# Two 32-expert stages: routing factors spread by DMA instead of a matmul, and gate and up issued eight steps ahead of down

**Profiler page.** The page is one execution under the profiler, slowest core; times in us unless marked ns, Lnnn a source line. Parts: engine busy times, 40 slices in busy tenths (PEclk is TensorE's granted clock), DMA queues, the critical chain, the costliest instruction groups (busy, mean ns, idle before and its releaser), DMA issues. The chain is left out here.

```text
span 2270.7 us, 27033 instructions
## 1 busy us (share of the span) xinstructions
PE 1872.5 (82%) x9294; PEld 997.4 (44%) x9295; DVE 1036.5 (46%) x2415; ACT 762.6 (34%) x1102; POOL 158.6 (7%) x245
## 2 busy tenths in 40 slices
PE   7687976499999899799679988996669963988998
PEld 2325653143343555444344445554423332555554
DVE  5743338467763333400450044445723355664444
ACT  5351312045555123222131211111368843531111
POOL 0103020000000111200100010001000010010000
PEclk9797987589999699899889979998679985579999
DMA  3413111200100211000000000000011001100000
GB/s 88 143 38 135 35 32 42 78 22 25 41 23 1 117 37 36 11 0 0 0 1 0 0 11 11 17 14 7 27 61 40 14 9 58 74 11 8 17 14 29
DMA packets 46563, 75.41 MB, mean 33 GB/s; under 512 B 6019, under 2 KB 35971, under 8 KB 44039
## 3 DMA queue, kind: packets, MB, share of 16 engines
q1 hardware_dynamic: 44384, 69.94, 9.2%
q0 software_dynamic: 2048, 4.20, 0.6%
q10 hardware_dynamic: 39, 0.07, 0.0%
HBM read 53.09 MB, written 14.61 MB: 30 GB/s over the span
## 5 line engine op out<-in xcount | busy, mean ns | idle before, releaser
L898 PE MATMUL psum<-f_h,w 128*128 128x512 f32 (+1 forms) x512 | 223.4, 594 | 8.6 <-ACT f_h L869 6.2
L1560 DVE TENSOR_REDUCE a_most<-psum 128x1 f32<-128x512 f32 (+3 forms) x304 | 189.5, 660 | 89.0 <-PE psum L1412 75.3
L1532 ACT ACTIVATE a_probs<-psum 128x1024 f32<-128x1024 f32 (+2 forms) x160 | 143.5, 937 | 181.6 <-PE psum L1439 132.8
L2065 ACT ACTIVATE t_silu<-psum 128x512 f32<-128x512 f32 x136 | 81.0, 597 | 344.9 <-PE psum L2131 320.8
L2253 DVE TENSOR_TENSOR t_prod<-t_silu,psum 128x512 f32<-128x512 f32 x128 | 88.1, 688 | 220.9 <-PE psum L2133 220.9
L2142 PEld LDWEIGHTS psum<-t_slot,t_hid 128*128 128x128 f32 x1088 | 145.0, 196 | 55.7 <-issue 34.4
L2142 PE MATMUL psum<-t_slot,t_hid 128*128 128x128 f32 x1088 | 149.0, 281 | 13.5 <-DVE t_hid L2257 7.4
L1409 PE MATMUL psum<-a_ks,a_qs 72*128 72x512 bf16 (+3 forms) x384 | 123.9, 358 | 42.3 <-DMA a_ks<-scratch_k 27.2
L898 PEld LDWEIGHTS psum<-f_h,w 128*128 128x128 f32 x512 | 96.0, 190 | 131.7 <-issue 118.9
L1532 ACT ACTIVATE ga_probs<-psum 128x1024 f32<-128x1024 f32 (+2 forms) x160 | 138.0, 952 | 35.3 <-PE psum L1436 35.3
L2131 PE MATMUL psum<-xnT,t_slot 128*128 128x512 f32 x256 | 134.1, 606 | 15.4 <-PE psum L2142 15.4
(11 more groups left out here) (356 smaller groups left out, 2987.2 us busy)
## 6 DMA issues: line engine op xcount, KB each, us to landing
m_experts<-experts_dram SPq DMA_DIRECT2D x14, 768.0 KB, 10.6
t_slot<-experts_dram SPq DMA_DIRECT2D x34, 192.0 KB, 2.4
c_halves<-xnT SPq DMA_DIRECT2D x48, 128.0 KB, 2.3
a_qs<-scratch_q SPq DMA_DIRECT2D x24, 192.0 KB
a_ks<-scratch_k SPq DMA_DIRECT2D x24, 192.0 KB
ga_qs<-scratch_q SPq DMA_DIRECT2D x24, 192.0 KB
la_qs<-scratch_q SPq DMA_DIRECT2D x24, 192.0 KB
m_rows<-sorted_x SPq DMA_DIRECT2D x46, 64.0 KB, 1.9
```

Source lines behind the costliest of these rows:

```text
L898: ins = pe.matmul(core.psum[:, HID[n % 2], :], w(name, i * HT + j), src, start=(i == 0), stop=(i == HT - 1))
L1532: act.activation(probs[:, (n * BLOCKS + b) % PROBS, h0:h0 + heads, 0:wide], src, ACT.Exp, scale=SCALE).then_inc(probs_ready, 1)
L1560: v.tensor_reduce(most[:, h0:h0 + heads, at], src, AX.X, ALU.max).then_inc(max_read, 1)
L2065: act.activation(silu[:, buf, :], core.psum[:, bank, :], ACT.Silu).then_inc(silu_ready, 1)
```

**Timings so far.**

| | before |
|---|---|
| median of three executions | 2243.6 us (2243.53 to 2262.2) |
| profiled execution, its own time | 2272.53 us |
| its span in the trace | 2270.7 us |
| mean granted TensorE clock | 0.874 |
| TensorE busy / VectorE busy / ScalarE busy | 1872.5 / 1036.5 / 762.6 us |
| first 32-expert stage: start to loop, loop | 1327.2 to 1373.2, 1373.2 to 1573.0 us |
| second 32-expert stage: start to loop, loop | 2021.0 to 2063.0, 2063.0 to 2262.8 us |

**Reference program.**

```python
def _L3_ffn_ref(x, Wg, W1, W2, W3, Ws1, Ws2, Ws3):
    ...
    scores = jax.nn.softmax(xf @ Wg, axis=-1)
    weights, indices = jax.lax.top_k(scores, TOP_K)
    ...
    for e in range(E):
        pos = jnp.nonzero(pair_expert == e, size=C, fill_value=P)[0]
        ...
        out = swiglu(xg, W1[e], W2[e], W3[e]) * w[:, None]
        y = y.at[tok].add(out)
    z = swiglu(xf, Ws1, Ws2, Ws3)
    return (y + z).reshape(B, S, D)
...
x = x + 0.5 * _L3_ffn_ref(_layernorm(x, axis=-1), ...)
x = x + _L3_attn_ref(_layernorm(x, axis=-1), ...)
x = x + 0.5 * _L3_ffn_ref(_layernorm(x, axis=-1), ...)
```

**Modification.** The factors are no longer split and spread by a matmul. They are transposed, copied to SBUF, stored to DRAM as 32 rows of 2048, and for each pair two DMAs read one row each into 64 partitions (three buffers of 2048 columns by 128 partitions). VectorE's second multiplication reads them from SBUF. The gate and up matmuls have two banks each, the loop is unrolled, and in its steady part step n's gate and up follow the down product of step n - 8. The first 12 steps (four shared, eight of the experts) run ahead of the factors: for those ScalarE copies the up product out of PSUM and GpSimd multiplies. There are five buffers of expert weights instead of two, and ten of products. In the queue of SyncE the factors of a pair stand ahead of the weights of a later one. The ranks of the routing come from two matmuls with one VectorE operation fewer.

```diff
-    def __init__(self, core, ctx, tag, x_in=None):
+    def __init__(self, core, ctx, tag, x_in=None, banks=BANKS):
         self.k = core
+        self.banks = banks
...
-def top4_stage(core, w5, w5_in, masks, select, select_in, dram_experts, tag):
+def top4_stage(core, w5, w5_in, dram_experts, dram_factor, tag):
     nc = core.nc
     E, TOP, CAPACITY = 32, 4, 4 * N * 4 // 32
     PAIRS = E // 2
...
+    HALF = P // 2
+    STEPS = NC + PAIRS * NC
+    EARLY = 3 * NC
+    LAG = EARLY - NC
+    SLOTS, FACTORS, PRODS, HIDS = 5, 3, LAG + 2, 2
+    LOGITS, RANKS, TOTALS, TURNED = 3, 3, 2, 2
+    def g_bank(n):
+        return 4 + 2 * (n % 2)
+    def u_bank(n):
+        return 5 + 2 * (n % 2)
+    def pair_of(n):
+        return n // NC - 1
...
-        split = core.sb(ctx, tag + "split", [P, NT, P // E, E], BF16)
-        parts = core.sb(ctx, tag + "parts", [PARTS * E, N], BF16)
-        slot = [core.sb(ctx, f"{tag}slot{s}", [P, 3, P]) for s in range(SLOTS + 1)]
+        before = core.sb(ctx, tag + "before", [P, P])
+        turned = core.sb(ctx, tag + "turned", [P, NC, P])
+        spread = core.sb(ctx, tag + "spread", [P, FACTORS, N])
+        shared = core.sb(ctx, tag + "shared", [P, 3, P])
+        slot = core.sb(ctx, tag + "slot", [P, SLOTS, 3, P])
         silu = core.sb(ctx, tag + "silu", [P, 2, CH])
-        prod = core.sb(ctx, tag + "prod", [P, 2, CH])
-        hid = core.sb(ctx, tag + "hid", [P, 2, CH])
+        upper = core.sb(ctx, tag + "upper", [P, 2, CH])
+        prod = core.sb(ctx, tag + "prod", [P, PRODS, CH])
+        hid = core.sb(ctx, tag + "hid", [P, HIDS, CH])
...
+        def prod_done(eng, n):
+            if n < EARLY:
+                eng.wait_ge(early_ready, n + 1)
+            else:
+                eng.wait_ge(prod_ready, n - EARLY + 1)
         @block.gpsimd
         def _(g):
+            ln.pool(g)
             g.memset(inside[:, :, :], 1.0).then_inc(set_up, 1)
             g.memset(inside_t[:, :, :], 1.0).then_inc(set_up, 1)
             g.wait_ge(set_up, 2)
             g.memset(inside[:, :, 0:1], 0.0).then_inc(set_up, 1)
             g.memset(inside_t[:, :, 0:1], 0.0).then_inc(set_up, 1)
-            g.memset(split[:, :, PARTS:P // E, :], 0.0).then_inc(set_up, 1)
-            ln.pool(g)
+            for n in range(EARLY):
+                g.wait_ge(silu_ready, n + 1)
+                g.wait_ge(upper_ready, n + 1)
+                if n >= PRODS:
+                    g.wait_ge(down_pe, n - PRODS + 1)
+                g.tensor_tensor(prod[:, n % PRODS, :], silu[:, n % 2, :], upper[:, n % 2, :], ALU.mult).then_inc(early_ready, 1)
         @block.sync
         def _(sp):
...
+            def weights(pair):
+                if pair >= SLOTS:
+                    sp.wait_ge(down_pe, (pair - SLOTS + 2) * NC)
+                sp.dma_start(slot[:, pair % SLOTS, :, :], dram_experts[pair]).then_inc(slot_in[pair % SLOTS], 16)
+            def factors(pair):
+                if pair >= FACTORS:
+                    sp.wait_ge(hid_ready, (pair - FACTORS + 1) * NC)
+                for e in range(2):
+                    row = dram_factor[2 * pair + e:2 * pair + e + 1, :].broadcast_to([HALF, N])
+                    sp.dma_start(spread[e * HALF:(e + 1) * HALF, pair % FACTORS, :], row).then_inc(spread_in[pair % FACTORS], 16)
+            sp.dma_start(shared[:, :, :], dram_experts[PAIRS]).then_inc(shared_in, 16)
+            for pair in range(SLOTS):
+                weights(pair)
+            sp.wait_ge(turn_copied, 1)
+            for t in range(TPC):
+                rows = dram_factor.rearrange("e (c t q) -> t e c q", t=TPC, q=P)[t]
+                sp.dma_start(rows, turned[t * E:(t + 1) * E, :, :]).then_inc(factor_stored, 16)
+            sp.wait_ge(factor_stored, TPC * 16)
+            for pair in range(FACTORS):
+                factors(pair)
+            for pair in range(PAIRS):
+                if pair + FACTORS < PAIRS:
+                    factors(pair + FACTORS)
+                if pair + SLOTS < PAIRS:
+                    weights(pair + SLOTS)
         @block.scalar
         def _(act):
-            for c in range(NC):
+            def evacuate(n):
+                act.wait_ge(gate_pe, n + 1)
+                if n >= 2:
+                    prod_done(act, n - 2)
+                act.activation(silu[:, n % 2, :], core.psum[:, g_bank(n), :], ACT.Silu).then_inc(silu_ready, 1)
+                if n < EARLY:
+                    act.wait_ge(up_pe, n + 1)
+                    act.activation(upper[:, n % 2, :], core.psum[:, u_bank(n), :], ACT.Copy).then_inc(upper_ready, 1)
+            ln.scalar(act, 0)
+            ln.scalar(act, 1)
+            for c in range(2, NC):
+                evacuate(c - 2)
                 ln.scalar(act, c)
+            evacuate(2)
             act.wait_ge(shifted, 1)
             act.activation(prob[:, :, :], logit[:, :, :], ACT.Exp).then_inc(exps, 1)
...
+            for n in range(3, EARLY - 2):
+                evacuate(n)
+            act.wait_ge(turn_pe, 1)
+            act.activation(turned[:, :, :].rearrange("p c q -> p (c q)"), core.psum[:, TURNED, :], ACT.Copy).then_inc(turn_copied, 1)
+            for n in range(EARLY - 2, STEPS):
+                evacuate(n)
...
+            def ranks():
...
+                pe.matmul(core.psum[:, TOTALS, :], core.c("ones"), picks, start=True, stop=True)
+                pe.matmul(core.psum[:, RANKS, :], before[:, :], picks, start=True, stop=True).then_inc(ranks_pe, 1)
...
+            def turn():
+                pe.wait_ge(factor_ready, 1)
+                pe.wait_ge(ranks_read, 1)
+                for c in range(NC):
+                    ins = pe.transpose(core.psum[:, TURNED, c * P:(c + 1) * P], factor[:, TPC * c:TPC * (c + 1), :].rearrange("p t e -> p (t e)"), core.c("ident"))
+                ins.then_inc(turn_pe, 1)
...
+            def up(n):
+                c, pair = n % NC, pair_of(n)
+                sl = shared[:, :, :] if pair < 0 else slot[:, pair % SLOTS, :, :]
+                if n == 0:
+                    pe.wait_ge(shared_in, 16)
+                elif c == 0:
+                    pe.wait_ge(slot_in[pair % SLOTS], 16 * (pair // SLOTS + 1))
                 xc = core.xnT[:, c * CH:(c + 1) * CH]
...
+                if n >= 2:
+                    pe.wait_ge(silu_ready, n - 1)
+                pe.matmul(core.psum[:, g_bank(n), :], sl[:, 0, :], xc, start=True, stop=True).then_inc(gate_pe, 1)
+                if 2 <= n < EARLY + 2:
+                    pe.wait_ge(upper_ready, n - 1)
+                elif n >= EARLY + 2:
+                    pe.wait_ge(prod_ready, n - 2 - EARLY + 1)
+                pe.matmul(core.psum[:, u_bank(n), :], sl[:, 1, :], xc, start=True, stop=True).then_inc(up_pe, 1)
+            def down(n):
+                c, pair = n % NC, pair_of(n)
+                if pair < 0:
+                    pe.wait_ge(early_ready, n + 1)
+                    left, weights = prod[:, n % PRODS, :], shared[:, 2, :]
+                else:
+                    pe.wait_ge(hid_ready, n - NC + 1)
+                    left, weights = hid[:, n % HIDS, :], slot[:, pair % SLOTS, 2, :]
                 for t in range(TPC):
-                    ins = pe.matmul(core.psum[:, c, t * P:(t + 1) * P], hid[:, buf, t * P:(t + 1) * P], sl[:, 2, :],
-                                    start=first and t == 0, stop=False, skip_group_check=True)
+                    ins = pe.matmul(core.psum[:, c, t * P:(t + 1) * P], left[:, t * P:(t + 1) * P], weights,
+                                    start=pair < 0 and t == 0, stop=False, skip_group_check=True)
                 ins.then_inc(down_pe, 1)
...
+            ln.tensor(pe, 0)
+            ln.tensor(pe, 1)
+            logits(0)
+            up(0)
+            ln.tensor(pe, 2)
+            logits(1)
+            up(1)
+            ln.tensor(pe, 3)
+            logits(2)
+            up(2)
+            logits(3)
+            for n in (3, 4, 5):
+                up(n)
+            pe.wait_ge(ln.xnT_ready, NC)
+            down(0)
+            up(6)
             ranks()
-            shared_down(1)
-            shared_up(3)
+            down(1)
+            for n in (7, 8, 9):
+                up(n)
             turn()
...
+            up(10)
+            pe.wait_ge(turn_copied, 1)
+            down(2)
+            down(3)
+            up(11)
+            for n in range(EARLY, STEPS):
+                down(n - LAG)
+                up(n)
+            for n in range(STEPS - LAG, STEPS):
+                down(n)
...
+            def weigh(n):
+                pair, c = pair_of(n), n % NC
+                if c == 0:
+                    v.wait_ge(spread_in[pair % FACTORS], 32 * (pair // FACTORS + 1))
+                prod_done(v, n)
+                if n >= NC + HIDS:
+                    v.wait_ge(down_pe, n - HIDS + 1)
+                v.tensor_tensor(hid[:, n % HIDS, :], prod[:, n % PRODS, :], spread[:, pair % FACTORS, c * CH:(c + 1) * CH], ALU.mult).then_inc(hid_ready, 1)
```

(151 more changed lines are left out.)

**After the run.** Run time went down by 3.4%.

| | before | after |
|---|---|---|
| median | 2249.62 us (2243.53 to 2262.2) | 2173.13 us (2163.45 to 2189.57) |
| ratio after / before | | 0.9656, 95% interval 0.9611 to 0.9701 |
| span of the profiled execution | 2270.7 us | 2168.6 us |
| first 32-expert stage | 246.5 us | 210.9 us |
| second 32-expert stage | 243.0 us | 212.3 us |

The account below looks back on a forecast made before the run. TensorE was taken to set the end in both 32-expert stages. Per stage 34 us off the loop's work plus 14 from early steps less 8 for the new chain gave 40, 80 in all: 2164 us, range 2142 to 2196.

Parts of the forecast that it names:

- a step is TensorE's own work, and falls from 2.82 to 2.59 us without the factor matmul: Steady expert steps: nothing waits on TensorE; removing the factor matmul saves 64 x 0.23 = 15 us per stage.
- 19 us per stage go at the ends of the loop's iterations: Expert loop: 64 steps would be 180.5 us but it lasts 199.8; unrolling with downs eight steps behind saves 19 us.
- the last down product's wait for its input: Eight iteration ends of the expert loop: the last down waits for its own product, part of the 19 us.
- the empty banks: Start of each loop iteration: the next iteration starts from empty banks, part of the 19 us per stage.
- eight gate and up pairs ahead of the factors save 14 us per stage: Stretch ahead of the loop: TensorE is busy 22.8 of 31.3 us, so 8 x 1.7 = 14 us of work fits there.
- the new chain of transpose, store and load costs 8 us per stage: Before the first weighed product: store and load about 9 us, half hidden, plus lost clock and ScalarE's waits; 8 us off.
- The strongest way to the other side: Expert steps: slow spread reads make 16 pairs take 226 us against 199.8, ending near 2296 us; slower by over 1% 0.06.

**Why the prediction was right.**

The direction, the mechanism and the time held (2173 us measured, 2164 forecast), and the cause is that TensorE had been the limit of both 32-expert stages: what the change took from its order of work came off the end. With only the loop written out in the kernel before, its stages took 34.5 us less; with the factor matmul's cost put back into the kernel after, 26.7 us came back. The stages got 66.2 us shorter in the trace, of a measured 76.5 us (67 to 88 by the interval). The other 10 us aren't shown to be the change's: untouched stretches of the program differ by as much from one execution to the next. So it is in part luck that the whole came within 4 us of the 80 forecast: by the stages the forecast was 14 us too high, with terms that were off both ways. Point by point:

- That a step is TensorE's own work, and falls from 2.82 to 2.59 us without the factor matmul: right. The step is 2.61 us. With an idle matmul of the same shape put back it is 2.83, and the two stages together grow by 26.7 us; the forecast had 30 for this term.
- That 19 us per stage go at the ends of the loop's iterations: right in size, 38 forecast for both stages and 34.5 measured when only the loop was written out and the waits for TensorE's own matmuls were taken away in the kernel before. The account of it was in part another. Of 2.1 us that an iteration lost, 0.63 is the last down product's wait for its input, as forecast. But 0.45 us went in the middle, where TensorE waited for its own down product in order to free the weights, and 1.03 us between the last down product and the next gate, with such a wait and the loop's turn. With eight steps of 2.83 us this makes 24.7 of the 24.8 us of an iteration (the loop's 198.2 us, from 1373.2 to 1571.4, divided by 8), so next to nothing is left for the empty banks that the forecast named. Nor do single banks cost anything in steady steps: written out with single banks, each step takes 2.83 us.
- That eight gate and up pairs ahead of the factors save 14 us per stage: mis-sized, by the stages of the traces. Holding them back until the factors were there cost 8.3 us per stage on average, 16.7 in all (by the medians, with their spread, 28). The term took the early steps as free, but they share the routing's time: GpSimd's products stretch three routing operations of VectorE from 0.69 us to 1.6, where one was stretched without the early steps, and TensorE, at work on early steps, begins to transpose the factors at 1342.28, 2.8 us after VectorE had them (1339.51), where it is 0.05 us without early steps. So they arrive 51.9 us after the stage's start instead of 47.6.
- That the new chain of transpose, store and load costs 8 us per stage: a little low against no wait at all, and too high against the old chain, whose end the forecast put at nothing. With the first three pairs' factors read from the program's input at the start of the stage, without a wait, the stages were 10.2 us shorter on average. From the store's issue to the first weighing it is 11.3 us (1343.59 to 1354.85), not 9: the store takes 4.1 us to the issue of the reads, and the first pair's 1 MB 7.2 us, with the reads of three pairs on their way at once. 7.5 us of this is an idle TensorE, and the first step behind it takes 4.7 us (1355.60 to 1360.32) instead of 2.6, at a granted clock of 0.56. But the three-way split of the factors and the small matmuls that turned them went away with the change: with the early steps held back, the first gate of the experts started only 1.5 and 5.1 us later in the two stages than in the kernel before.
- The strongest way to the other side, spread reads too slow for the steps (14 us for a pair's 1 MB against 10.4 us of steps): it did not happen. Over the 56 steady steps the DMA engines were 52% busy at 117 GB/s, and no step but the first of a stage waited for factors.

The terms do not add up exactly (26.7 + 34.5 + 16.7 - 20.3 = 57.6 against 66.2 us), and need not: holding the steps back was measured with the wait for the factors still there, and the 20.3 us set the new chain against no wait. With 1.5 + 5.1 = 6.6 us for new chain less old chain, the sum is 71.3 us, 5 too high instead of 9 too low. What the split alone was worth was not measured.

**What to carry to other kernels.**

Where one engine is the limit of a loop, read its pace from start to start, and compare the loop's time with steps times pace: here 64 steps of 2.82 us, 180.5 us, against 198 us showed some 17.5 us per stage that no steady step shows, and writing the loop out got 34.5 us for both stages. A matmul that only copies rows across partitions can be moved to the DMA queues if the engine that issues matmuls is full and the queues are idle; the price is the latency of the first round trip through memory, so count what work is left to cover it, with the time that the early work itself adds to that chain. Before work is put on an idle engine beside a critical chain, ask which ports it shares with that chain.

**What the runs showed of the hardware.**

GpSimd and VectorE block each other on operations with two SBUF inputs. A VectorE multiplication or comparison of 128x512 takes 0.69 us alone and 1.60 to 1.64 us beside GpSimd's products, and GpSimd's own go from 1.27 us to 1.54 (4.62 us for three). When only one GpSimd product ran there, only the one VectorE operation that met it was long: it started at 1324.26, GpSimd's ended at 1325.30, and VectorE's at 1325.85, some 0.55 us behind. The Trainium skill says in "SBUF — State Buffer", section "SBUF: two separate sides", that the two share a port pair under an exclusive lock, held for a whole instruction, and that a VectorE operation with two SBUF inputs takes part against a GpSimd operation that reads SBUF; the trace agrees.

TensorE's clock was at the lower of its two levels (1.2 instead of 2.4 GHz) behind the pause of 7.5 us: in the first stage after the change the granted clock is 0.50 from 1355.60 to 1357.40 and 1.00 again from 1360.30 on. Behind pauses of 1.54 and 1.21 us, some 5 us apart, it stayed at 1.00 in the first stage (window 1332.70 to 1336.20); in the second stage, behind pauses of 1.53 and 1.20 us and the two rank matmuls, it is 0.50 from 1981.90 to 1983.60, and a down product took 1.68 us instead of 0.89.

The two rank matmuls of the routing take twice the time of other float32 matmuls of their shape at the full clock. In the second stage of the kernel before, no pause stands ahead of them:

```profile
2046.17 1.02 PE L2106 MATMUL psum<-xnT,t_slot 128*128 128x512 f32 x2
2047.03 1.88 PE L2112 MATMUL psum<-t_above,const 128*128 128x512 f32 x2
2048.74 1.90 PE L2113 MATMUL psum<-t_above,const 128*128 128x512 f32 x2
2050.46 1.07 PE L2142 MATMUL psum<-t_slot,t_hid 128*128 128x128 f32 x8
```

At a granted clock of 1.00 they take 1.71 and 1.72 us to the next start, the up matmul ahead of them 0.86. After the change it is 1.79 us in the first stage (1332.71 to 1334.50), again at 1.00. They read the chosen places with a step: `above[:, :, :].rearrange("p t e -> p e t")` makes neighbouring columns lie 32 elements apart, while gate and up read neighbouring elements. That the step is the reason was not tested.
